# A two-layer attention and FFN kernel: all instruction orders replanned, all 16 probability tiles turned by DMA, the second FFN product deferred, low halves subtracted on GpSimd alone

### Which function is being tuned?

```python
# layer 0
xn = layernorm(x)
s  = softmax(q(xn) @ k(xn).T) * NORM_FACT @ v(xn)      # one head, 1024 keys per batch
g  = silu(xn + 0.5 * (silu(layernorm(xn) @ w1 + b1) @ w2 + b2))   # dequantised weights, 128 -> 512 -> 128
x  = x + s * g
# layer 1
xn = layernorm(x)
s  = out_proj(attention over the two batches, 16 heads of 8)
g  = silu(mixture of 8 experts, top 2 by the router)   # gate/up 128 -> 256, down 128 -> 128, clipped
x  = x + s * g
```

### Which lines change?

All 16 tiles are split before they are turned, and each is turned by two DMAs; the TensorE transposes of probabilities are gone. ScalarE still copies the high halves (now from SBUF), and all low halves are made by GpSimd (`LOWS_BY_POOL`), two subtractions of 128x512 a tile. The hidden rows of fc1 are kept for all four chunks, in space that layer 1 uses later, and fc2 runs between the attention tiles; the split of the experts' weights therefore waits for the last fc2. The gate of layer 0 is made of a tanh on ScalarE and a product on VectorE. GpSimd computes reciprocal roots with a power; the Newton steps are gone. PSUM is eight banks that are assigned anew, and every engine's order is new, to the end of layer 1. Of the orders, TensorE's is shown up to the start of layer 1.

```diff
-        prow_hi = [hT_lo[:, j * KEYS:(j + 1) * KEYS] for j in range(2)]
-        prow_lo = [q1_sb[:, :].bitcast(f16), q2_sb[:, :, :].rearrange("p f d -> p (f d)").bitcast(f16)]
-        BY_DMA = BT + 3
+        prow_hi, prow_lo = ([t[:, j, :, :].rearrange("p s n -> p (s n)") for j in range(2)] for t in (qk_hi, qk_lo))
...
+        LOWS_BY_POOL = (2, 2, 2, 2, 2, 2, 2, 2, 2, 2, 2, 2, 2, 2, 2, 2)
...
+        hidden = ([yT[:, f, :] for f in range(FB)],
+                  thirds(x1T_hi[:, :], x1T_lo[:, :]),
+                  [halved[:, f * CHUNK:(f + 1) * CHUNK] for f in range(FB)],
+                  thirds(*(g[:, :, :, :].rearrange("p e h d -> p (e h d)") for g in (gup_hi, gup_lo))))
...
             def turn_by_dma(t, columns, rows, landed):
-                j, k = t % 2, t - BY_DMA + 1
-                sp.wait_ge(row_hi_ready, 2 * k)
+                j = t % 2
+                sp.wait_ge(row_hi_ready, 2 * (t + 1))
                 if landed is rows_lo_in:
-                    sp.wait_ge(row_lo_pool, k)
-                    sp.wait_ge(row_lo_dve, k)
-                sp.wait_ge(o_done, t - 1)
+                    lows_ready(sp, t)
+                if t >= 2:
+                    sp.wait_ge(o_done, t - 1)
                 sp.dma_start_transpose(columns[:, j, :].rearrange("p (m q) -> p m q", q=P),
                                        rows[j]).then_inc(landed[j], 16)
...
+            turn_by_dma(0, pT_hi, prow_hi, rows_hi_in)
+            turn_by_dma(0, pT_lo, prow_lo, rows_lo_in)
...
+            def roots(c, which):
+                r = slice(c * CT, (c + 1) * CT)
+                pool.wait_ge(variances_ready, c + 1)
+                g.tensor_tensor(rs[:, which, r], rs_arg[:, which, r], minus_half[:, which, r], ALU.pow)\
+                    .then_inc(roots_ready, 1)
...
+            def expert_high(e):
+                pool.wait_ge(l1_in, 16 * 4)
+                pool.wait_ge(fc2_done, CHUNKS)
+                g.tensor_copy(gup_hi[:, e, :, :], gup_sb[:, e, :, :]).then_inc(gup_ready, 1)
+            def expert_low(e):
+                pool.wait_ge(gup_ready, 2 * e + 1)
+                g.tensor_tensor(gup_lo[:, e, :, :], gup_sb[:, e, :, :], gup_hi[:, e, :, :],
+                                ALU.subtract).then_inc(gup_ready, 1)
...
-            def row_lo(t):
-                j, k = t % 2, t - BY_DMA
-                pool.wait_ge(row_hi_ready, 2 * k + 1)
-                if k >= 2:
+            def row_lo(t, h):
+                j = t % 2
+                r = slice(h * CHUNK, (h + 1) * CHUNK)
+                pool.wait_ge(row_hi_ready, 2 * t + h + 1)
+                if t >= 2:
                     pool.wait_ge(rows_lo_in[j], turned_rows(t - 2))
-                g.tensor_tensor(prow_lo[j][:, 0:CHUNK], probs[:, j, 0:CHUNK], prow_hi[j][:, 0:CHUNK],
+                g.tensor_tensor(prow_lo[j][:, r], probs[:, j, r], prow_hi[j][:, r],
                                 ALU.subtract).then_inc(row_lo_pool, 1)
...
+            def half_tanh(c):
+                act.wait_ge(u_ready, c + 1)
+                a.activation(FC2_BANK[c], u0[:, :], ACT.Tanh, scale=0.5).then_inc(gtanh_ready, 1)
+            def exp(t):
+                j = t % 2
                 act.wait_ge(max_ready, t + 1)
-                a.activation(probs[:, j, :], S[1 - j][:, :], ACT.Exp, bias=neg_max[:, ds(t, 1)],
+                if t >= 2:
+                    act.wait_ge(row_hi_ready, 2 * t - 2)
+                    lows_ready(act, t - 2)
+                a.activation(probs[:, j, :], LOGIT_PAIR[t][:, :], ACT.Exp, bias=neg_max[:, ds(t, 1)],
                              accum_out=row_sum[:, ds(t, 1)]).then_inc(exp_done, 1)
-            def half_hi(t, j, h):
-                act.wait_ge(pt_done, 2 * t + h + 1)
-                a.copy(pT_hi[:, j, h * CHUNK:(h + 1) * CHUNK], T[h]).then_inc(pt_hi_ready, 1)
-            def split_hi(t, j):
-                for h in range(2):
-                    half_hi(t, j, h)
+            def row_hi(t, h):
+                j = t % 2
+                r = slice(h * CHUNK, (h + 1) * CHUNK)
+                act.wait_ge(exp_done, t + 1)
+                if t >= 2:
+                    act.wait_ge(rows_hi_in[j], turned_rows(t - 2))
+                a.copy(prow_hi[j][:, r], probs[:, j, r]).then_inc(row_hi_ready, 1)
...
+            def twice_silu(c):
+                dve.wait_ge(gtanh_ready, c + 1)
+                v.scalar_tensor_tensor(gate0[:, ds(c * CT, CT), :], tiles_of(FC2_BANK[c]), 1.0,
+                                       tiles_of(u0[:, :]), ALU.add, ALU.mult).then_inc(gate0_ready, 1)
...
+            def fc2(c, *free):
+                after(pe, free)
+                pe.wait_ge(fc2_ready, 2)
+                pe.wait_ge(y_ready, FB * (c + 1))
                 for k in range(CT):
...
-            def turn(t, j):
-                pe.wait_ge(exp_done, t + 1)
-                for h in range(2):
-                    if not isinstance(t, int) or t >= 1:
-                        pe.wait_ge(pt_lo_ready, 2 * t - 1 + h)
-                    for k in range(CT):
-                        at = h * CHUNK + k * P
-                        ins = nc.tensor.transpose(T[h][:, k * P:(k + 1) * P], probs[:, j, at:at + P],
-                                                  ident[:, :])
-                    ins.then_inc(pt_done, 1)
-            def weighted(t, j, b):
-                if not isinstance(t, int) or t >= 1:
-                    pe.wait_ge(o_read, t)
+            def weighted(t, *free):
+                after(pe, free)
+                b, j = t // BT, t % 2
+                pe.wait_ge(v_lo_ready, 2 * (b + 1))
+                for landed in (rows_hi_in, rows_lo_in):
+                    pe.wait_ge(landed[j], turned_rows(t))
                 for m in range(BT):
-                    if m % CT == 0:
-                        pe.wait_ge(pt_lo_ready, 2 * t + m // CT + 1)
                     at, vt = slice(m * P, (m + 1) * P), b * BT + m
                     for n, (l, r) in enumerate(((pT_hi, v_hi), (pT_hi, v_lo), (pT_lo, v_hi))):
-                        ins = mm(O[:, 0:P], l[:, j, at], r[:, vt, :], start=(m == 0 and n == 0),
+                        ins = mm(O_BANK[t][:, 0:P], l[:, j, at], r[:, vt, :], start=(m == 0 and n == 0),
                                  stop=(m == BT - 1 and n == 2))
                 ins.then_inc(o_done, 1)
-            def body(t, j, b, b_logit):
-                turn(t, j)
-                if not isinstance(t, int) or t >= 1:
-                    weighted(t - 1, 1 - j, b)
-                if b_logit is not None:
-                    logit(t + 2, j, b_logit)
-            pe.wait_ge(consts_ready, 1)
-            columns(0)
-            for ready in (A_lo_ready, wv_ready):
-                pe.wait_ge(ready, 1)
-            k_and_v(0)
-            pe.wait_ge(fc1_lo_ready, 1)
...
-            turn(0, 0)
-            logit(2, 0, 0)
-            pe.wait_ge(k_lo_ready, CHUNKS + 1)
-            body(1, 1, 0, 0)
-            with pe.Fori(1, BT // 2 - 1) as half:
-                for j in range(2):
-                    body(2 * half + j, j, 0, 0)
-            body(BT - 2, 0, 0, 1)
-            body(BT - 1, 1, 0, 1)
-            body(BT, 0, 0, 1)
-            body(BT + 1, 1, 1, 1)
...
+            attention_weights()
+            x_columns(0)
+            values(0)
+            k_columns(0)
+            h_columns(0)
+            h_columns(1)
+            x_columns(1)
+            k_columns(1)
+            values(1, (A_lo_ready, 1))
+            logit(0, (h32_ready, 2))
+            logit(1, (v_lo_ready, 1), (k_lo_ready, 1))
+            h_columns(2, (xt_lo_ready, 1))
+            fc1(0, 0, (xt_lo_ready, 2))
+            h_columns(3, (k_lo_ready, 2))
+            fc1(0, 1, (v_lo_ready, 2))
+            fc1(0, 2, (h32_ready, 3))
+            fc1(0, 3, (y_ready, 1))
+            fc1(1, 0, (y_ready, 2))
...
+            fc1(3, 2, (y_ready, 11))
+            fc1(3, 3, (y_ready, 12))
+            x_columns(2, (y_ready, 13))
+            x_columns(3, (y_ready, 14))
+            fc2(0, (y_ready, 15))
+            logit(2, (exp_done, 1))
+            logit(3, (exp_done, 2))
+            fc2(1, (y_ready, 16))
+            weighted(0, (xt_lo_ready, 3))
+            logit(4, (exp_done, 3))
+            weighted(1, (xt_lo_ready, 4))
+            k_columns(2, (gate0_ready, 1))
+            logit(5, (exp_done, 4))
+            k_columns(3, (o_read, 1))
+            weighted(2, (gate0_ready, 2))
+            logit(6, (exp_done, 5))
+            weighted(3, (o_read, 2))
+            logit(7, (k_lo_ready, 4))
+            logit(8, (exp_done, 6))
+            weighted(4, (o_read, 3))
+            values(2, (o_read, 4))
+            values(3, (exp_done, 7))
+            weighted(5, (exp_done, 7))
+            logit(9, (exp_done, 8))
+            logit(10, (exp_done, 9))
+            weighted(6, (o_read, 5))
+            logit(11, (v_lo_ready, 4), (o_read, 6))
+            logit(12, (exp_done, 10))
+            weighted(7, (v_lo_ready, 3))
```

(385 more changed lines are left out.)

1311 lines of the change are left out of this document (542 added, 769 removed).

### What does the profiler show before the change?

How to read it: one execution, slowest core, us unless ns; L and a number is a source line. 1 busy time by engine, 2 the same in 40 slices (tenths; PEclk the granted TensorE clock), 3 DMA queues, 4 the chain that set the end, 5 groups by cost and what they waited for, 6 DMA issues and landing times.

```text
span 212.4 us, 4013 instructions
## 1 busy us (share of the span) xinstructions
PE 188.5 (89%) x1258; PEld 114.7 (54%) x1258; DVE 168.1 (79%) x406; ACT 142.3 (67%) x250; POOL 112.9 (53%) x170
## 2 busy tenths in 40 slices
PE   1086599999999999999697899999999999999982
PEld 0052587694978787865646544455444443544440
DVE  0989999333588788899788978989998989699834
ACT  0556219749667575768799679488975894896640
POOL 1066040449264444238978249867339939395940
PEclk9999889999999999999999999999999999999996
DMA  6890000000000000006676235323231404543521
GB/s 171 265 356 4 0 3 0 0 5 0 0 0 5 0 0 5 0 3 132 115 77 133 39 113 174 118 98 101 101 94 57 146 7 136 148 118 107 160 77 49
DMA packets 20946, 16.57 MB, mean 78 GB/s; under 512 B 11544, under 2 KB 15904, under 8 KB 20800
## 3 DMA queue, kind: packets, MB, share of 16 engines
q1 hardware_dynamic: 20352, 15.61, 26.8%
q10 hardware_dynamic: 576, 0.73, 1.3%
HBM read 12.60 MB, written 1.11 MB: 65 GB/s over the span
## 4 chain that ended last, share of the span: by engine, by line
PE 75%; DVE 12%; DMA 6%; issue 2%; ACT 2%; POOL 2%; DVEq 0%; ACTq 0%; SPq 0%; POOLq 0%
PE TT L1699 10%; PE S L1498 7%; PE S L1500 7%; PE S L1499 7%; PE O L1583 6%; PE S L1549 6%; PE TT L1571 4%; DMA pT_lo<-q_sb 4%; PE S L1699 3%; DMA x_sb<-x 2%; PE TT L1505 2%; PE X L1549 2%; PE TT L1704 1%; PE O L1500 1%; PE O L1499 1%
## 5 line engine op out<-in xcount | busy, mean ns | idle before, releaser
L535 POOL TENSOR_TENSOR hT<-s_sb,x_sb 128x512 f32<-128x512 f32 x15 | 19.1, 1275 | 13.0 <-PE TT L1699 11.9
L535 POOL TENSOR_TENSOR hT<-yT,gate 128x512 f32<-128x512 f32 x16 | 20.3, 1273 | 6.9 <-PE S L1699 5.5
L1699 PE MATMUL TT<-hT,down_sb 128*128 128x512 f32 x46 | 23.3, 598 | 0.0
L714 ACT CAST pT_hi<-TT 128x512 f16<-128x512 f32 x22 | 11.8, 589 | 13.7 <-PE TT L1571 12.4
L1117 DVE TENSOR_REDUCE neg_max<-S 128x1024 f32 (+1 forms) x11 | 13.5, 1224 | 7.7 <-PE S L1500 7.6
L486 POOL TENSOR_TENSOR hz<-sg,x_sb 128x128 f32 (+1 forms) x16 | 7.3, 457 | 19.3 <-DVE sg L1140 19.2
L434 POOL TENSOR_TENSOR hT_lo<-hT,hT_hi 128x512 f16<-128x512 f32 x4 | 4.6, 1158 | 21.4 <-DVE hT_hi L1057 21.4
L1583 PE MATMUL O<-v_lo,pT_hi 128*128 128x128 f16 x88 | 15.3, 219 | 0.0
L1583 PE MATMUL O<-v_hi,pT_hi 128*128 128x128 f16 x88 | 15.3, 219 | 0.0
L1583 PE MATMUL O<-v_hi,pT_lo 128*128 128x128 f16 x88 | 15.3, 219 | 0.0
L1129 DVE TENSOR_TENSOR pT_lo<-TT,pT_hi 128x512 f16<-128x512 f32 x22 | 14.1, 679 | 0.3 <-ACT pT_hi L714 0.3
(11 more groups left out here) (337 smaller groups left out, 621.1 us busy)
## 6 DMA issues: line engine op xcount, KB each, us to landing
gate<-halved_dram SPq DMA_DIRECT2D x16, 256.0 KB, 3.1
x_sb<-halved_dram SPq DMA_DIRECT2D x16, 256.0 KB, 3.3
x_sb<-x SPq DMA_DIRECT2D x4, 256.0 KB, 6.2
gup_sb<-gup SPq DMA_DIRECT2D x1, 1024.0 KB
out<-hz SPq DMA_DIRECT2D x3, 256.0 KB, 3.1
down_sb<-down SPq DMA_DIRECT2D x1, 512.0 KB
w_sb<-w1s SPq DMA_DIRECT2D x1, 260.0 KB
q_sb<-q ACTq DMA_DIRECT2D x1, 256.0 KB, 5.3
```

Source lines behind the costliest of these rows:

```text
L535: g.tensor_tensor(actw[:, n % 2, :], act32[n % 4], wb_slots[n % SLOTS], ALU.mult).then_inc(actw_ready, 1)
L714: a.copy(pT_hi[:, j, h * CHUNK:(h + 1) * CHUNK], T[h]).then_inc(pt_hi_ready, 1)
L1699: mm(SUM_BANK[c], down_sb[:, e, :], actw[:, n % 2, :], start=(e == 0), stop=(e == EXPERTS - 1)).then_inc(down_done, 1)
```

### What were the times without the change?

| Item | Value |
|---|---|
| Median of 3 runs | 213.45 us |
| The profiled execution | 214.29 us |
| Its span in the trace | 212.4 us |
| TensorE matmul busy | 188.5 us (89%) |
| VectorE busy | 168.1 us (79%) |
| ScalarE busy | 142.3 us (67%) |
| GpSimd busy | 112.9 us (53%) |
| Mean granted TensorE clock | 0.984 |

### Faster or slower?

Faster: a run takes 4.4% less time than it did.

The changed kernel takes 204.21 us (median of 4 runs, 203.56 to 205.13), beside 213.5 us for the kernel before (213.16 to 214.18). The ratio is 0.9564, 95% interval 0.952 to 0.9608: 4.4% faster, about 9.3 us.

The account below looks back on a forecast made before the run. The prediction took TensorE to bound the kernel in the attention loop, busy all 10.00 us from 70 to 80 us. It summed 213.45 - 11.4 (transposes) - 4 (start) + 1 (junction, new waits) = 199 us, range 193.5 to 205.5.

Parts of the forecast that it names:

- The transposes give 11.4 us: Attention loop: 80 transposes, 10.4 us busy, and tile 10's 8 more, about 1 us, leave TensorE: minus 11.4 us.
- GpSimd has room, as a tile's 24 matmuls are 5.3 us of TensorE: Attention tiles: GpSimd's added halves, about 2.3 us a tile, fit beside 24 value matmuls at 219 ns, 5.3 us.
- The DMAs run under the other tile's matmuls: Attention tiles: two DMAs a tile land 3.2 us after issue; with two buffers they can run under the other tile's matmuls.
- strongest way to a slower kernel: Each tile's chain too long for two buffers: TensorE waits 24 us over 16 tiles, about 226 us total; slower: 0.06.
- The start gives 4 us: Kernel start: VectorE loses its Newton steps and the new order has more work ready, taking 4 us off.
- The junction and new waits cost 1 us: Junction of the layers, with GpSimd's late expert-weight splits, and new waits from the new order: 1 us back net.

### Why was the prediction right, and where it was not?

The prediction was 199 us with a range of 193.5 to 205.5, and a chance of 0.93 for faster. The direction was right and 204.21 us lies inside the range, near its upper end. The forecast gain was 14.5 us, the measured one 9.3 us.

The main cause of the gain is that the attention tiles lose TensorE's 88 transposes of probabilities together with VectorE's 22 subtractions of their low halves. TensorE's work over the whole kernel fell from 188.5 to 177.5 us. The old kernel with both left out and nothing put in their place took 204.24 us, the whole change 204.21 us. With as many transposes put back the changed kernel took 212.77 us, with 10.6 us more of TensorE's work.

**The transposes give 11.4 us.** The size was right: TensorE's work fell by 11.0 us. The reason given was too simple. It said that what leaves TensorE there is time off the end, since TensorE was busy 10.00 us in 10. With the transposes alone left out of the old kernel only 2.3 us came off (211.28 us), and VectorE was busy 9.97 to 10.00 us in 10. Before the change VectorE had 2.98 us of work in a tile of 3.51 us. In that run some of its subtractions also met GpSimd's and took longer; without that, by an estimate, about 6 us would have come off. With VectorE's subtractions left out as well, 7.0 us more came off. The prediction knew that VectorE loses this work and gave it no part in the sum.

**GpSimd has room, as a tile's 24 matmuls are 5.3 us of TensorE.** This was wrong. 219 ns is how long one matmul lasts, not how far apart they are. The timeline of the kernel after:

```profile
57.10 0.22 PE L1715 MATMUL PAIR<-v_hi,pT_hi 128*128 128x128 f16 x1
57.16 0.22 PE L1715 MATMUL PAIR<-v_lo,pT_hi 128*128 128x128 f16 x1
57.21 0.22 PE L1715 MATMUL PAIR<-v_hi,pT_lo 128*128 128x128 f16 x1
```

They start 0.056 us apart, so 24 take 1.35 us. The Trainium skill, on the page "TensorE: Matmul & The Clock Gate", section "Wait — 56ns, not 53.3ns?", puts the start-to-start time of back-to-back matmuls of this width at 55.6 ns at the full clock; the trace agrees, with the granted clock at 1.00. A tile of the old kernel was 3.51 us long, and GpSimd's two subtractions (2.3 us) and its residual (0.46 us) are 2.8 us of that. That GpSimd has room for this work held by luck, as its argument did not: with the DMAs of the low halves left out of the changed kernel and all subtractions kept, GpSimd was 94 to 100% busy, TensorE was full from 60 to 90 us and the time was 201.69 us. The room is thin, though: in the changed kernel DMAs wait 2.9 us and exponentials 3.1 us for these subtractions.

**The DMAs run under the other tile's matmuls.** Mostly. TensorE waits 3.7 us for them in six places, and with the DMAs of the low halves left out, and so no wait for the subtractions either, the kernel took 2.5 us less (204.21 less 201.69). Their median landing time, 3.2 us, stayed as it was, but with tiles of about 4 us (the 16 pairs are issued over 60 us) and not of over 5.3 us two buffers leave little to spare; the DMA engines are 70 to 100% busy there. The prediction kept the chain of copy, subtractions and DMAs as its strongest way to a slower kernel and put it at 24 us, where 2.5 us were measured.

**The start gives 4 us.** This term was mis-sized: TensorE's idle time up to 30 us fell from 14.6 to 13.4 us, 1.2 us. Its timeline shows the two waits of the kernel before and the three of the kernel after:

```profile
10.59 1.08 PE L1505 MATMUL TT<-ident,xn 128*128 128x128 f32 x4 [5.60 <-DVE xn L1039]
23.16 0.66 PE L1505 MATMUL TT<-ident,xn 128*128 128x128 f32 x4 [3.41 <-DVE xn L1039]
```

```profile
9.10 1.09 PE L1634 MATMUL PAIR<-ident,xn 128*128 128x128 f32 x4 [4.20 <-DVE xn L1138]
12.70 0.27 PE L1628 MATMUL PAIR<-wv_hi,xT_hi 128*128 128x128 f16 x1 [2.51 <-DVE xT_lo L1165]
...
19.13 0.61 PE L1628 MATMUL PAIR<-xT_hi,A_hi 128*128 128x512 f16 x1 [2.35 <-DVE xT_lo L1165]
```

The first transposes start 1.5 us earlier (9.10, before 10.59 us). The power on GpSimd is no small thing: five calls take 7.1 us, 1432 ns each on average, where one operation of a Newton step took VectorE about 0.17 us. The old wait of 3.4 us at 23 us is gone, but two of about 2.4 us for the low half of the columns stand in its place. Before them VectorE works without a pause, at statistics of rows and at other low halves (from 10.2 to 12.5 us and from 16.8 to 19.1 us): it loses only 2.4 us of work up to 30 us (23.1 to 20.7 us), and it still sets the pace there. The prediction took a wait that it could name for one that the change would take away.

**The junction and new waits cost 1 us.** Measured: the junction is 0.8 us better, the tiles have 2.2 us more idle and the rest of layer 1 0.8 us more, 2.2 us in all. The sum in TensorE's time is then -11.0 - 1.2 + 2.2 = -10.0 us, the change of the span.

What the new orders and the deferred second FFN product are worth alone was not run. The equal times of the old orders without both loads and of the whole change suggest that all else that is new wins back about what the low halves' path costs, and no more; the two kernels differ in many parts, so the match of their times to 0.03 us says no more than that.

### What carries over to other kernels?

Before counting work off the busiest engine, divide each engine's busy time in that stretch by the number of rounds: the second busiest sets how much can come off (here 2.98 of 3.51 us, so at most 0.53 us a tile until VectorE was relieved too). Take TensorE's time in a loop from the spacing of starts, never from the duration of one matmul times its number. Work moved to another engine in a fixed order must be placed where its inputs are ready: half of the subtractions put on VectorE, 15.7 us of work, made the changed kernel 20 us slower, with the row maxima late behind them and TensorE's granted clock lower after its waits.

### What did the runs show of the hardware?

VectorE's subtraction of 128x512 with both inputs in SBUF took 0.69 us (median) when GpSimd had no subtractions of its own, and up to 1.34 us when the two engines had half of them each. The timeline of that run:

```profile
64.50 1.15 POOL L552 TENSOR_TENSOR qk_lo<-probs,qk_hi 128x512 f16<-128x512 f32 x1 [0.58 <-ACT qk_hi L789]
...
64.97 1.23 DVE L1195 TENSOR_TENSOR qk_lo<-probs,qk_hi 128x512 f16<-128x512 f32 x1 [1.00 <-ACT qk_hi L789]
```

VectorE's instruction starts 0.47 us into GpSimd's, and it ends 0.55 us after GpSimd's has ended: 1.23 us is the rest of GpSimd's, 0.68 us, and 0.55 of its own 0.69 us. The Trainium skill, on the page "SBUF — State Buffer", section "SBUF: two separate sides", calls the port pair that VectorE, with two SBUF inputs, and GpSimd share an exclusive lock, on which the loser waits for the other's whole instruction; the trace agrees but for 0.14 us of overlap. The old kernel read one input of these subtractions from PSUM, and none of its 22 took over 0.69 us. GpSimd is held up in the same way: with the transposes alone left out of the old kernel, its subtraction of experts' weights took 1.18 us when it started just behind one of VectorE's, against 0.67 us before.

A GpSimd power on 4 columns took 1.03 us and one on 8 columns 1.70 us on average, where a subtraction of 512 columns took 1.16 us.
